# Keeping the triangle product in SBUF, turned by TensorE, instead of storing it to DRAM

### What is the reference?

```python
z_n = layernorm(z, norm_g, norm_b)                 # z: 384 x 384 x 128, f32
a = linear(z_n, Wa, ba) * sigmoid(linear(z_n, Wga, bga))
b = linear(z_n, Wb, bb) * sigmoid(linear(z_n, Wgb, bgb))
x = einsum('ijd,jkd->ikd', a, b)                   # per channel d: 384 x 384 by 384 x 384
x = layernorm(x, normo_g, normo_b)                 # over the 128 channels
y = z + linear(x, Wo, bo) * sigmoid(linear(z_n, Wgo, bgo))
# second layer, on y
left = y @ W_left + b_left + y @ W_eq + b_eq
right_sum = sum over k of (y @ W_right + b_right)
out = left * right_sum * sigmoid(y @ W_gate + b_gate)
result = layernorm(out @ W_out + b_out + y) * ln_scale + ln_bias
```

### What was edited?

x is no longer stored to DRAM. In `triangle`, once a pair's product (2 channels x 48 rows on the partitions, 384 tokens in the free dimension) is copied to SBUF, TensorE transposes it in three blocks of 128 tokens into one of two new PSUM banks, ScalarE squares it from there, and VectorE copies its used columns into the channels 2m and 2m+1 of a, which have been multiplied by then. The buffer of a therefore gets the channel innermost (`[P, LB, ROWS_OWN, D]` and no longer `[P, LB, D, ROWS_OWN]`). The sums of x and of the squares are kept in the turned form, and their two halves are added by VectorE at the start of `finish`, where TensorE multiplied them with `fold`. In `finish`, TensorE transposes each row of x from that buffer into the bank that the row's product with Wo uses afterwards, and ScalarE copies it to SBUF; the loads of x are gone.

```diff
-            at = shorter.enter_context(nc.sbuf_tensor("a_turned", [P, LB, D, ROWS_OWN], F32))
+        rows_by_token = sb("a_then_x", [P, LB, ROWS_OWN, D])
@@ project, VectorE
-                    dve.tensor_tensor(at[:, u % LB, :, u // LB], own_bank(u)[:, 0:D], ...
+                    dve.tensor_tensor(at[:, u % LB, u // LB], own_bank(u)[:, 0:D], ...
@@ triangle, SyncE
-            def store(m):
-                sp.wait_ge(x_copied, m + 1)
-                for e in range(PAIR):
-                    sp.dma_start(x_view[PAIR * m + e], x_out[m % out_ring][e * HALF_P:e * HALF_P + R])\
-                        .then_inc(x_stored[m % out_ring], 16)
@@ triangle, VectorE
+            def keep(m):
+                dve.wait_ge(x_squared, m + 1)
+                turned = ps_turned[m % turned_ring][:, 0:L].rearrange("p (n e i) -> p n i e", n=LB, e=PAIR)
+                dve.tensor_copy(a_then_x[:, :, :, PAIR * m:PAIR * (m + 1)], turned[:, :, 0:R]).then_inc(x_kept, 1)
             def add(m):
-                dve.tensor_tensor(x_sum[:], ps_x[m % x_ring][0:PAIR_P, 0:L], x_sum[:], ALU.add).then_inc(x_summed, 1)
+                dve.tensor_tensor(x_sum[:], ps_turned[m % turned_ring][:, 0:L], x_sum[:], ALU.add).then_inc(x_summed, 1)
@@ triangle, ScalarE
             def copy(m):
                 act.wait_ge(x_multiplied, PAIR * (m + 1))
-                wait(act, x_stored[m % out_ring], (m // out_ring) * 16 * PAIR)
+                wait(act, x_turned, m + 1 - out_ring)
...
+            def square(m):
+                act.wait_ge(x_turned, m + 1)
                 wait(act, squares_summed, m - 1)
-                act.activation(x_square[m % 2][:], ps_x[m % x_ring][0:PAIR_P, 0:L], ACT.Square).then_inc(x_squared, 1)
+                act.activation(x_square[m % 2][:], ps_turned[m % turned_ring][:, 0:L], ACT.Square).then_inc(x_squared, 1)
@@ triangle, TensorE
-                        last = pe.matmul(ps_x[...], at[:, n, d],
+                        last = pe.matmul(ps_x[...], a_then_x[:, n, :, d],
                                          b_raw[d % B_RING][:, n * L:(n + 1) * L], start=n == 0, stop=n == LB - 1)
...
+            def turn(m):
+                pe.wait_ge(x_copied, m + 1)
+                wait(pe, x_kept, m + 1 - turned_ring)
+                wait(pe, x_summed, m + 1 - turned_ring)
+                for n in range(LB):
+                    last = pe.transpose(ps_turned[m % turned_ring][:, n * P:(n + 1) * P],
+                                        x_out[m % out_ring][:, n * P:(n + 1) * P], identity[:])
+                last.then_inc(x_turned, 1)
             for m in range(pairs):
                 multiply(m)
+                if m > 0:
+                    turn(m - 1)
+            turn(pairs - 1)
@@ finish, SyncE
-                sp.dma_start(xt[k][:], x_dram[:, c * CR * L:(c + 1) * CR * L]).then_inc(x_loaded[k], 16)
@@ finish, TensorE
+            def turn_x(n):
+                wait(pe, proj_ready, n - 1)
+                for t in range(LB):
+                    last = pe.transpose(ps_q[n % 2][:, t * P:(t + 1) * P], x_rows[:, t, n], ident[:])
+                last.then_inc(x_row_turned, 1)
             def project_x(n):
-                if n % CR == 0:
-                    pe.wait_ge(x_loaded[slot(n)], loads(n))
-                wait(pe, proj_ready, n - 1)
+                pe.wait_ge(x_row_copied, n + 1)
...
             def step(r):
-                for part, row in ((transpose_y, r - 1), (project_x, r + 1), (multiply_out, r - 3), (multiply_y, r - 1)):
+                for part, row in ((transpose_y, r - 1), (project_x, r + 1), (turn_x, r + 2), (multiply_out, r - 3), (multiply_y, r - 1)):
@@ finish, ScalarE
+            def copy_x(n):
+                act.wait_ge(x_row_turned, n + 1)
+                wait(act, q_ready, n - 1)
+                act.activation(xt[n % 2][:], ps_q[n % 2][:, 0:L], ACT.Identity).then_inc(x_row_copied, 1)
...
-                for part, row in ((right_sums, r - 3), (scale_w_out, r - 3), (copy_y, r - 1),
+                for part, row in ((right_sums, r - 3), (scale_w_out, r - 3), (copy_y, r - 1), (copy_x, r + 2),
                                   (normalise, r - TO_NORM), (sigmoid1, r - 1)):
```

More of the change, by code:

```diff
@@ L63 @@
 HALF_P = 64
-PAIR_P = HALF_P + ROWS_OWN
 CR = 4
@@ L117, in scratch @@
         return nc.dram_tensor(name, (D, size + PAD), F32, kind="Internal").ap()[:, 0:size]
-    b_dram, x_dram = scratch("b_scratch", TOKENS), scratch("x_scratch", TOKENS_OWN)
+    b_dram = scratch("b_scratch", TOKENS)
     gate0_dram = nc.dram_tensor("gate0_scratch", z_rows.shape, F32, kind="Internal").ap()
@@ L151, in bass_pair_layers @@
             const[n] = raw[n + "_row"]
-        x_sum = raw["weights"][0:PAIR_P, 0:L // D].rearrange("p a b -> p (a b)")
-        square_sum = sb("square_sum", [PAIR_P, L])
+        x_sum = raw["weights"][:, 0:L // D].rearrange("p a b -> p (a b)")
+        square_sum = sb("square_sum", [P, L])
+        rows_by_token = sb("a_then_x", [P, LB, ROWS_OWN, D])
         with ExitStack() as shorter:
-            at = shorter.enter_context(nc.sbuf_tensor("a_turned", [P, LB, D, ROWS_OWN], F32))
             incoming = shorter.enter_context(nc.sbuf_tensor("incoming", [P, LOAD_RING * LOAD_G * GT * D], F32))
@@ L161, in bass_pair_layers @@
             project(nc, z_all, b_dram, gate0_dram, {"weights": weights, "columns": columns, "rows": rows},
-                    raw, const, at, incoming, b_loaded)
-            triangle(nc, at, incoming, b_loaded, b_dram, x_dram, x_sum, square_sum)
-        finish(nc, z_rows, gate0_dram, x_dram, x_sum, square_sum, out, const)
+                    raw, const, rows_by_token, incoming, b_loaded)
+            triangle(nc, rows_by_token, incoming, b_loaded, b_dram, x_sum, square_sum, const["identity"])
+        finish(nc, z_rows, gate0_dram, rows_by_token, x_sum, square_sum, out, const)
 OWN, OF_B = ("Wa", "Wga", "Wgo"), ("Wb", "Wgb")
@@ L486, in gate_own @@
                     dve.wait_ge(own_sigmoid, u + 1)
-                    dve.tensor_tensor(at[:, u % LB, :, u // LB], own_bank(u)[:, 0:D], own_gates[h % OWN_SLOTS][:, u % GT, 0:D],
+                    dve.tensor_tensor(at[:, u % LB, u // LB], own_bank(u)[:, 0:D], own_gates[h % OWN_SLOTS][:, u % GT, 0:D],
                                       ALU.mult).then_inc(own_gated, 1)
@@ L798, in b_slot, with triangle @@
     return incoming[:, k * LB * L:(k + 1) * LB * L]
-def triangle(nc, at, incoming, b_loaded, b_dram, x_dram, x_sum, square_sum):
+def triangle(nc, a_then_x, incoming, b_loaded, b_dram, x_sum, square_sum, identity):
     b_view = b_channels(b_dram)
-    x_view = x_dram.rearrange("d (i k) -> d i k", k=L)
-    x_ring, out_ring, pairs = 6, 3, D // PAIR
+    x_ring, turned_ring, out_ring, pairs = 6, 2, 3, D // PAIR
     R = ROWS_OWN
@@ L809, in sb, with ps @@
             return ctx.enter_context(nc.sbuf_tensor(name, shape, dt))
+        def ps(name):
+            return ctx.enter_context(nc.psum_tensor(name, [P, 512], F32))
         def sem(name):
@@ L814, in triangle @@
         b_raw = [b_slot(incoming, k) for k in range(B_RING)]
-        x_out = [sb(f"x_out{k}", [PAIR_P, L]) for k in range(out_ring)]
-        x_square = [sb(f"x_square{k}", [PAIR_P, L]) for k in range(2)]
-        ps_x = [ctx.enter_context(nc.psum_tensor(f"ps_x{k}", [P, 512], F32)) for k in range(x_ring)]
+        x_out = [sb(f"x_out{k}", [P, L]) for k in range(out_ring)]
+        x_square = [sb(f"x_square{k}", [P, L]) for k in range(2)]
+        ps_x = [ps(f"ps_x{k}") for k in range(x_ring)]
+        ps_turned = [ps(f"ps_turned{k}") for k in range(turned_ring)]
         banks_cleared = sem("banks_cleared")
-        x_stored = [sem(f"x_stored{k}") for k in range(out_ring)]
         x_multiplied = sem("x_multiplied")
         x_copied = sem("x_copied")
+        x_turned = sem("x_turned")
+        x_kept = sem("x_kept")
         x_squared = sem("x_squared")
@@ L834, in load_b @@
                 sp.dma_start(b_raw[d % B_RING], b_view[d]).then_inc(b_loaded[d % B_RING], 16)
-            def store(m):
-                sp.wait_ge(x_copied, m + 1)
-                for e in range(PAIR):
-                    sp.dma_start(x_view[PAIR * m + e], x_out[m % out_ring][e * HALF_P:e * HALF_P + R])\
-                        .then_inc(x_stored[m % out_ring], 16)
             for d in range(B_EARLY):
                 sp.dma_start(b_raw[d][EARLY_P:], b_view[d, EARLY_P:]).then_inc(b_loaded[d], 16)
-            for d in range(B_EARLY, B_RING):
+            for d in range(B_EARLY, D):
                 load_b(d)
[L847 to L856, removed]
         @block.vector
         def _(dve):
+            def keep(m):
+                dve.wait_ge(x_squared, m + 1)
+                turned = ps_turned[m % turned_ring][:, 0:L].rearrange("p (n e i) -> p n i e", n=LB, e=PAIR)
+                dve.tensor_copy(a_then_x[:, :, :, PAIR * m:PAIR * (m + 1)], turned[:, :, 0:R]).then_inc(x_kept, 1)
             def add(m):
-                dve.wait_ge(x_squared, m + 1)
```

(91 more changed lines are left out.)

### What did one profiled run look like?

One profiled execution on the slowest core, in us unless ns is written; L12 is line 12 of the kernel. 1 busy time (PEld: TensorE's weight loads), 2 busy tenths in 40 slices (PEclk: granted clock), 3 DMA queues, 4 the chain that ended last, 5 costly groups with the idle time before them and its releaser, 6 DMA issues. The chain is left out here.

```text
span 1096.4 us, 18836 instructions; the slowest of 8 cores (1082.5 to 1096.4 us)
## 1 busy us (share of the span) xinstructions
PE 949.1 (87%) x5182; PEld 721.7 (66%) x5182; DVE 742.7 (68%) x2016; ACT 757.8 (69%) x1651; POOL 724.8 (66%) x774
## 2 busy tenths in 40 slices
PE   7999999999999999999999955655566656999993
PEld 6899998888888888888888722222222225888882
DVE  7888778999999999999999511111111114799997
ACT  3688889999999999999999902221221221588886
POOL 4777757888889888888888712222222224688885
PEclk9999999999999999999999989898988897999997
DMA  9676687899989898998898889999999978736742
GB/s 258 190 208 200 185 219 242 279 292 265 312 280 299 265 302 282 292 293 286 282 267 273 256 235 320 315 313 318 308 317 312 312 251 268 254 123 231 240 165 115
DMA packets 85143, 285.72 MB, mean 261 GB/s; under 512 B 9265, under 2 KB 34354, under 8 KB 75954
## 3 DMA queue, kind: packets, MB, share of 16 engines
q1 hardware_dynamic: 85042, 284.53, 83.2%
HBM read 180.69 MB, written 103.81 MB: 259 GB/s over the span
## 5 line engine op out<-in xcount | busy, mean ns | idle before, releaser
L678 POOL TENSOR_TENSOR gated_b<-linear,gate 128x512 f32<-128x512 f32 x192 | 248.1, 1292 | 92.6 <-ACT linear L621 83.4
L913 PE MATMUL ps_x<-incoming,a_turned 128*48 128x384 f32 x768 | 164.7, 573 | 108.1 <-DMA incoming<-b_scratch 108.0
L474 DVE TENSOR_TENSOR zt_low<-ps_zt,zt_high 128x512 fp32r<-128x512 f32 x288 | 197.9, 687 | 50.2 <-ACT zt_high L609 50.1
L441 DVE BATCH_NORM_STATS2 stats<-incoming 128x6 f32<-128x256 f32 x576 | 224.8, 425 | 5.2 <-DMA incoming<-z_all 5.2
L661 POOL TENSOR_TENSOR zn<-incoming,rstd 128x384 f32<-128x384 f32 x252 | 205.0, 828 | 0.0
L889 POOL TENSOR_TENSOR square_sum<-square_sum,x_square 112x384 f32<-112x384 f32 x64 | 63.8, 996 | 206.0 <-ACT x_square L879 205.7
L913 PEld LDWEIGHTS ps_x<-incoming,a_turned 128*48 128x48 f32 x768 | 59.9, 138 | 212.6 <-issue 202.7
L864 DVE TENSOR_TENSOR raw_weights<-ps_x,raw_weights 112x384 f32<-112x384 f32 x64 | 35.7, 558 | 231.8 <-ACT x_square L879 231.8
L615 ACT ACTIVATE gate<-ps_gate,bgb_col 128x512 f32<-128x512 f32 x267 | 185.3, 694 | 7.7 <-PE ps_gate L736 2.5
L877 ACT ACTIVATE x_out<-ps_x 112x384 f32<-112x384 f32 x64 | 31.5, 492 | 220.0 <-DMA x_scratch<-x_out 201.0
L609 ACT ACTIVATE zt_high<-ps_zt 128x512 fp32r<-128x512 f32 x288 | 174.2, 605 | 2.6 <-PE ps_zt L728 0.9
(11 more groups left out here) (166 smaller groups left out, 1822.2 us busy)
## 6 DMA issues: line engine op xcount, KB each, us to landing
incoming<-z_all SPq DMA_DIRECT2D x144, 512.0 KB, 7.7
b_scratch<-gated_b SPq DMA_DIRECT2D x71, 1024.0 KB, 6.7
incoming<-b_scratch SPq DMA_DIRECT2D x122, 576.0 KB, 13.5
gate_scratch<-own_gates SPq DMA_DIRECT2D x36, 256.0 KB, 3.3
x_scratch<-x_out SPq DMA_DIRECT2D x128, 72.0 KB, 10.8
fxt<-x_scratch SPq DMA_DIRECT2D x12, 768.0 KB, 8.0
fgate<-gate_scratch SPq DMA_DIRECT2D x12, 768.0 KB, 9.4
fz<-z_rows SPq DMA_DIRECT2D x12, 768.0 KB, 10.5
```

Of the source, the lines that this page charges most:

```text
L441: dve.bn_stats(stats[s % STATS_RING][:, ((g % STATS_G) * GT + t) // 2, :], z_tiles(g)[:, t:t + 2].rearrange("p t c -> p c t")).then_inc(me ...
L474: dve.tensor_tensor(zt_low[g % zt_ring][:], ps_zt[g % turned_ring][:], zt_high[g % zt_ring][:].bitcast(F32), ALU.subtract).then_inc(low_do ...
L678: pool.tensor_tensor(to, linear[of_pool(g) % linear_slots][:], gate[g % gate_slots][:], ALU.mult)\
L913: last = pe.matmul(ps_x[m % x_ring][e * HALF_P:e * HALF_P + R, 0:L], at[:, n, d], b_raw[d % B_RING][:, n * L:(n + 1) * L], start=n == 0, s ...
```

### How long did it take before?

| | |
|---|---|
| timed, 2 runs | median 1114.51 us (1112.59 to 1116.42) |
| profiled execution, its own time | 1098.52 us |
| its span, slowest core | 1096.4 us |
| busy: PE, DVE, ACT, POOL | 949.1 (87%), 742.7 (68%), 757.8 (69%), 724.8 (66%) us |
| channel products, first to last matmul start | 638.9 to 901.7 us |
| there, 700 to 750 us | PE busy 31.18 us, DMA share 1.00, 317 GB/s |
| last stage, first product with Wo | 913.5 us |
| there, 1000 to 1060 us | PE busy 60.00, DVE 54.59, ACT 49.36, POOL 53.93 us, DMA share 0.67, 224 GB/s |

### What was expected?

DMA was taken to bound the channel products and TensorE the last stage. 1114.5 - 30 (stores) - 3 (entry of the last stage) + 16 (transposes) = 1097.5 us; expected 1097 us, range 1078 to 1117.

### What happened to the run time?

Faster: a run takes 2.4% less time than it did.

| | before | after |
|---|---|---|
| median of all timed runs | 1115.51 us | 1090.18 us |
| ratio, like with like | | 0.9763 (95% interval 0.9735 to 0.9792) |
| profiled execution, its own time | 1098.52 us | 1072.03 us |
| its span, slowest core | 1096.4 us | 1070.1 us |

The change made the kernel 2.4% faster, 26.3 us between the two spans. Where it went follows from the same four instants of each trace: the start of the first and of the last channel product, and of the first and last transpose of y (first and last start of the groups `ps_x` and `ps_y`).

A forecast was written before the change was run, and what follows sets the result against it.

The forecast's parts named there:

- The outcome called likeliest: Whole kernel: a time within 2% of the old one, chance 0.56; faster by over 2% had 0.35, slower 0.09.
- The main cause: Channel products: DMA is the limit, so without the 128 stores of x the loads of b fill the queue; about 30 us less.
- The step that failed: Channel products: all 128 stores are 9.4 MB, which at 315 GB/s is 30 us, the stage's expected shortening.
- The entry of the last stage: Between the stages: the first row waits 10.86 us for z behind x and the gate; one of three transfers goes, about 3 us less.
- about even: Between the stages: the last turning of the products replaces the landing of the last store, with about no net change.
- The last stage: Rows on a TensorE without gaps: three transposes cost 0.33 us per row, 16 us more for 48 rows; ScalarE's copy just fits.
- What was to stay hidden: Channel products: added transposes and copies take under 1.5 us per pair and engine, against about 3.7 us of loads per pair.
- a's new layout: Channel products: a's channels become strided for the weight load, which costs nothing while TensorE idles.
- The writes of a in the first stage: First stage: these writes become contiguous and free VectorE time that bounds nothing.
- The slow side: Last stage stalls at about 4.3 us per row, 52 us more; stores used queue gaps, giving back 8 us: about 1156 us.

### Why was the prediction right in direction and too small?

The forecast was 17 us less, 1097.5 us from 1114.5; the spans differ by 26.3 us and the ratio is 0.9763, so the kernel is faster by 2.4% and not by 1.5%. The outcome called likeliest was a change within 2%; the measured one lies beyond it, though 0.9763 of 1114.5 us, 1088 us, is inside the stated range of 1078 to 1117. The mechanism was right, and one term of its sum was too small.

**The main cause, confirmed.** The prediction said that DMA bounds the channel products and that the 128 stores of x in the queue cost time one for one. So it is: without the stores the stage went from 262.8 to 226.7 us on the slowest core; with the stores alone put back into the changed kernel it took 262.5 us and the kernel 1106 to 1107 us on the two cores that kept a high clock, against 1066 to 1070 us on the cores of the changed kernel. The same transfers from a fixed buffer of zeros, so that no copy waits for them to land, made the stage 259.5 us. It is the room in the DMA queue that was gained, and hardly the waits: the trace before shows 201 us in which ScalarE's copy waits for a store to land and 108 us in which TensorE waits for a load, and by these runs the first of these is worth about 3 us or nothing.

**The step that failed: the size of that term.** The prediction priced the stores at their bytes, 9.4 MB at 315 GB/s, 30 us. The stage gave back 36.1 us on the slowest core. Between its first and its last product that core moved 81.0 MB before and 72.2 MB after, and the 8.8 MB between them are 28 us at the later mean rate (72.2 MB in 226.7 us). The other 8 us are the rate itself: with the stores in the queue the core moved 315 GB/s over 200 us, with loads alone 330 GB/s, and the prediction had left the rate as it was.

How large that part is differs from core to core. Cores 0 to 3 moved 322 to 324 GB/s with the same stores in the queue, and their stage gave back 31 us in the median, about the forecast. Cores 4 to 7 moved 315 to 316 GB/s and gave back 38 us; they set the time of the kernel before. Why these four were slower is open.

What lowers the rate is open too. Zeros stored in 128 transfers of 72 KB lowered it from 332 to 334 GB/s to 318 to 320 GB/s and made the stage 258.6 us with packets of 4608 B and 259.5 us with packets of 1536 B, where the same chip took 222.4 to 223.7 us without stores; so it is not the size of the data packets. The same 9.4 MB in 16 transfers of 576 KB, on another chip, made it 251.8 us in the median of four cores. That points to the number of transfers, some 0.06 us for each if it is that alone. But on that same chip 128 small loads of as many bytes let four cores move 322 to 325 GB/s, and the 16 large stores 321 to 326 GB/s, so the number of transfers alone does not explain it. A part of the direction, writes among reads, is not excluded.

The Trainium skill, "DMA: Bandwidth & Descriptors", Specifications, lists an HBM limit of about 358 GB/s per core, half of a stack's 716 GB/s. By this the 330 GB/s of loads alone is 8% below what the memory gives. The trace agrees with it as an upper bound, since no core of any run came above 334 GB/s from 650 to 850 us; no run here shows which part of the path sets 330.

**The entry of the last stage, confirmed.** One of three queued transfers goes, said to be 3 us. The interval from the last product to the first y went from 18.4 to 14.1 us, 2.2 of it the landing of z (10.86 to 8.64 us) and 2 us from the last product to the issue of that load of z (6.4 to 4.4 us): the landing of the last store and the issue of the first load of x are gone from there and the turning of the last pair is in, where "about even" was said.

**The last stage, confirmed.** Three transposes of 0.33 us per row on a TensorE without gaps were to cost 16 us. They cost 14.1 us on the slowest core, and leaving them and ScalarE's copy of x out gave 14.0 us back. ScalarE's copy of 0.49 us fits as forecast (43.5 of 50 us busy), and the tighter reuse of the projection's banks shows no stall: a row went from 3.25 to 3.55 us (first to last y by 47).

**What was to stay hidden, stayed hidden, though it was not free.** TensorE went from about 31 to 37 of 50 us in the product stage. The prediction took a's new layout as without cost for idle TensorE. The weight loads of 48 columns did slow down, from 138 to 181 ns in the mean, but none of it reached the end: the DMA share stayed at 1.00. The writes of a in the first stage did get shorter, from 0.39 to 0.29 us, and as said bounded nothing: the first product came at 638.7 us where it had come at 638.9.

**The slow side did not happen.** It needed both a last stage at 4.3 us per row (it is 3.55) and stores that lived in gaps of the queue (there were none: the share was 1.00 in the stretch of 700 to 750 us).

Sum, with what was measured: -36.1 - 4.3 + 14.1 = -26.3 us.

### What carries over to other kernels?

In a stretch where the DMA share is 1.00, bytes taken out of the queue shorten the stage by their time: here 28 us for the 8.8 MB that fewer were moved in it. They can also change the rate of what stays, here from 315 to 330 GB/s on the slowest core and another 8 us. So price the bytes at the mixed rate as the least, look at the rate on every core and not only on the slowest, and allow for a higher one. Moving work from a full queue to TensorE pays where TensorE idles (the transposes among the products cost nothing) and is paid in full where it does not (0.33 us in each of 48 rows), so price the two ends of such a change from their own stage.

### What did the runs show of the hardware?

A weight load whose 48 columns lie 512 B apart in SBUF was slower than one from adjacent words. The groups of the two profile pages, before and after (mean of one is the number behind the busy time):

```profile
L913 PEld LDWEIGHTS ps_x<-incoming,a_turned 128*48 128x48 f32 x768 | 59.9, 138 | 212.6 <-issue 202.7
```

```profile
L910 PEld LDWEIGHTS ps_x<-incoming,a_then_x 128*48 128x48 f32 x768 | 76.8, 181 | 104.7 <-issue 37.4
```

138 ns became 181 (median 123 to 174), 0.04 to 0.05 us for each of 768. The work beside it changed as well, and no run changed the layout alone, so that the layout is the cause is likely and not shown. The Trainium skill, "SBUF — State Buffer", Door 1: The DMA port swizzle, says that accesses which leave a 16-byte line each time pay a penalty; the trace agrees for this read.

The writes of a show the same from the other side. VectorE wrote 128 channels 192 B apart before and writes them in adjacent words now (min, median, max ns):

```profile
L487 DVE TENSOR_TENSOR a_turned<-ps_lin,own_gates x87: 365/396/420, 27.2 to 167.4; 128x128 f32<-128x128 f32 x87
```

```profile
L485 DVE TENSOR_TENSOR a_then_x<-ps_lin,own_gates x87: 265/291/293, 27.6 to 168.6; 128x128 f32<-128x128 f32 x87
```

The granted clock of the product stage was 0.83 to 0.93 before, with TensorE busy for 29 to 31 of 50 us, and 1.00 after, with 36 to 38 (slowest cores, four stretches of 50 us). Why it rose was not tried. It is worth nothing to a stage that waits for loads: in the run with added loads cores 0 and 1 had a clock of 0.80 to 0.81 all through it and took 256.1 and 258.6 us, and the cores at 0.97 to 1.00 for most of it took 254.4 to 262.4 us. In the same run the work ahead of it gave way: the first product came at 687 to 724 us in place of 638.
